# First chunk of a fused attention and feed-forward kernel: x loaded by tiles on two queues, two transposes reordered, one split over two PSUM banks

## The diff under test

Three things, all in chunk 0. The load of x is issued tile by tile, tiles 0 and 2 on SyncE's queue, tiles 1 and 3 on ScalarE's, in place of one half of two tiles on each; a half now waits for two loads. On TensorE the transposes of the second tile's probabilities stand ahead of the values of tile 2 instead of behind them. The fourth tile's four transposed blocks go to two PSUM banks, two blocks each, with a signal after each pair; ScalarE copies them in two pieces, and TensorE's attention product of that tile waits for each piece separately.

```diff
-        def load_x0(eng, h):
-            eng.dma_start(x_tok[:, h * 2 * D:(h + 1) * 2 * D].rearrange("p (j d) -> p j d", j=2),
-                          x_in[0, h * H:(h + 1) * H, :].rearrange("(j p) d -> p j d", p=P)
-                          ).then_inc(x0_loaded[h], 16)
+        def load_x0(eng, j):
+            eng.dma_start(x_tok[:, j * D:(j + 1) * D], x_in[0, j * P:(j + 1) * P, :]
+                          ).then_inc(x0_loaded[j // 2], 16)
...
             load_x0(sp, 0)
+            load_x0(sp, 2)
             sp.dma_start(dense_raw[:, DT * D:2 * DT * D], ov_in).then_inc(dense_loaded, 16)
...
                 first_sum_eps(1)
-                copy(pT0[:, TRI0[3]:TRI0[3] + 4 * P], pT0_bank[3][:, 0:4 * P], pT0_psum, 4, pT0_set[3])
+                copy(pT0[:, TRI0[3]:TRI0[3] + 2 * P], pT0_bank[3][:, 0:2 * P], pT0_psum, 4, pT0_set[3])
+                copy(pT0[:, TRI0[3] + 2 * P:TRI0[3] + 4 * P], main[3][:, 2 * P:4 * P], pT0_psum, 5,
+                     pT0_set[3])
...
             load_x0(act, 1)
+            load_x0(act, 3)
             act.dma_start(dense_raw[:, 0:DT * D], qk_in).then_inc(dense_loaded, 16)
...
-                dve.wait_ge(x0_loaded[0], 16)
+                dve.wait_ge(x0_loaded[0], 32)
                 norm_stats("x", 0, 0, x_tile)
                 add_eps("x", 0, 0)
-                dve.wait_ge(x0_loaded[1], 16)
+                dve.wait_ge(x0_loaded[1], 32)
...
             def first_probs_transposed(j):
                 pe.wait_ge(probs_set, j + 1)
                 for t in range(j + 1):
-                    last = pe.transpose(pT0_bank[j][:, t * P:(t + 1) * P],
+                    bank = main[3] if j == 3 and t >= 2 else pT0_bank[j]
+                    last = pe.transpose(bank[:, t * P:(t + 1) * P],
                                         probs0[:, TRI0[j] + t * P:TRI0[j] + (t + 1) * P], ident[:, :])
-                last.then_inc(pT0_psum, 1)
+                    if t == j or (j == 3 and t == 1):
+                        last.then_inc(pT0_psum, 1)
 
             def first_attend(j):
...
                 pe.wait_ge(pT0_set[j], 1)
                 for t in range(j + 1):
+                    if j == 3 and t == 2:
+                        pe.wait_ge(pT0_set[j], 2)
...
                 first_probs_transposed(0)
+                first_probs_transposed(1)
                 first_values(2)
-                first_probs_transposed(1)
                 first_attend(0)
                 first_attend(1)
```

## The computation

```python
def attn(x, qk, ov):                       # x: (8, 512, 256) float32
    scores = einsum('bsd,de,bte->bst', x, qk, x) / 16
    attn = softmax(where(causal, scores, -inf))
    return einsum('bst,btd,de->bse', attn, x, ov)

def ffn(x):                                # w1, w2, h1, h2, w3 ternary; s are scales per output feature
    h = silu(x @ w1.T * s1) * (x @ w2.T * s2)      # 256 -> 1024
    h = gelu(h @ h1.T * sh1)                       # 1024 -> 1024, exact gelu
    h = gelu(h @ h2.T * sh2)                       # 1024 -> 1024
    return h @ w3.T * s3                           # 1024 -> 256

x = x + layernorm(attn(layernorm(x), qk, ov))
x = x + layernorm(ffn(layernorm(x)))
```

## The kernel as it stood

| | us |
|---|---|
| median of 3 runs | 773.08 |
| profiled execution, its own time | 773.04 |
| its span in the trace | 771.2 |
| TensorE busy (PE) | 762.6 (99%) |
| VectorE busy (DVE) | 552.5 (72%) |
| ScalarE busy (ACT) | 382.6 (50%) |
| first x load issued, then landed | 0.75, then 3.87 |
| SyncE's queue spends on issuing one load of x | 0.44 |
| end of chunk 0's attention on TensorE | 28.30 |
| first product of the second feed-forward layer | 45.33 |

### One profiled run, no edit

The page is one execution under the profiler, slowest core; times in us unless marked ns, Lnnn a source line. Parts: engine busy times, 40 slices in busy tenths (PEclk is TensorE's granted clock), DMA queues, the critical chain, the costliest instruction groups (busy, mean ns, idle before and its releaser), DMA issues.

```text
span 771.2 us, 11019 instructions
## 1 busy us (share of the span) xinstructions
PE 762.6 (99%) x3932; PEld 653.3 (85%) x3932; DVE 552.5 (72%) x1363; ACT 382.6 (50%) x618; POOL 112.8 (15%) x134
## 2 busy tenths in 40 slices
PE   8999999999999999999999999999999999999997
PEld 7888888888888888888888888888888888888886
DVE  5897885858778686877868688595885958946114
ACT  5786534654445634556336463364634655345331
POOL 4753011201011010110201102011020100101001
PEclk9999999999999999999999999999999999999999
DMA  9910010110100000010000100001000010000000
GB/s 338 378 56 0 1 55 4 48 33 28 28 28 31 24 27 27 27 54 0 27 27 27 54 0 27 27 27 54 0 27 27 27 55 0 0 0 27 1 1 29
DMA packets 18296, 31.95 MB, mean 41 GB/s; under 512 B 2016, under 2 KB 13920, under 8 KB 16864
## 3 DMA queue, kind: packets, MB, share of 16 engines
q1 hardware_dynamic: 17424, 30.83, 11.2%
q10 hardware_dynamic: 848, 0.80, 0.4%
HBM read 27.41 MB, written 4.22 MB: 41 GB/s over the span
## 4 chain that ended last, share of the span: by engine, by line
PE 97%; DVE 2%; issue 0%; DMA 0%; POOL 0%; POOLq 0%; ACT 0%; DVEq 0%
PE main L1187 60%; PE main L1156 13%; PE side L1082 4%; PE side L1081 4%; PE side L1080 4%; PE side L1204 4%; PE main L1204 3%; PE main L1379 1%; PE side L1335 1%; PE main L1319 1%; PE side L1300 0%; PE side L1308 0%; DMA x_tok<-in_x 0%; PE side L1379 0%; PE main L1292 0%
## 5 line engine op out<-in xcount | busy, mean ns | idle before, releaser
L1187 PE MATMUL main<-hid_hi,w 128*128 128x512 f32 x1024 | 398.8, 389 | 0.0
L1187 PE MATMUL main<-hid_lo,w 128*128 128x512 f32 x1024 | 398.8, 389 | 0.0
L1187 PEld LDWEIGHTS main<-hid_lo,w 128*128 128x128 f32 x1024 | 192.3, 188 | 39.2
L1187 PEld LDWEIGHTS main<-hid_hi,w 128*128 128x128 f32 x1024 | 192.3, 188 | 39.1
L498 ACT ACTIVATE hid_new<-main,scales 128x512 f32<-128x512 f32 x128 | 88.2, 689 | 212.6 <-PE main L1187 212.4
L665 DVE TENSOR_TENSOR hid_lo<-hid_new,hid_hi 128x512 fp32r<-128x512 f32 x128 | 94.3, 737 | 117.8 <-ACT hid_hi L498 116.9
L1156 PE MATMUL main<-fT_lo,w 128*128 128x512 f32 x224 | 87.2, 389 | 0.0
L498 ACT ACTIVATE hid_hi<-main,scales 128x512 fp32r<-128x512 f32 x128 | 87.2, 681 | 0.0
L1156 PE MATMUL main<-fT_hi,w 128*128 128x512 f32 x224 | 87.2, 389 | 0.0
L747 DVE STREAM_TRANSPOSE turned<-probs 32x96 f32<-32x96 f32 (+1 forms) x224 | 75.4, 336 | 11.0 <-ACT probs L507 7.9
L471 ACT ACTIVATE gated<-main,scales 128x512 f32<-128x512 f32 x56 | 38.7, 690 | 75.1 <-PE main L1156 75.1
(11 more groups left out here) (162 smaller groups left out, 1102.8 us busy)
## 6 DMA issues: line engine op xcount, KB each, us to landing
w_raw<-in_h SPq DMA_DIRECT2D x8, 1024.0 KB, 20.0
x_feat<-in_xT SPq DMA_DIRECT2D x7, 512.0 KB, 3.7
x_rows<-rows_kept SPq DMA_DIRECT2D x7, 512.0 KB, 3.4
x_tok<-in_x SPq DMA_DIRECT2D x7, 512.0 KB, 3.8
out<-y_tok SPq DMA_DIRECT2D x7, 512.0 KB, 2.9
w_raw<-in_w SPq DMA_DIRECT2D x3, 1024.0 KB, 10.5
n_tok<-in_x SPq DMA_DIRECT2D x6, 512.0 KB, 3.8
resid<-in_x SPq DMA_DIRECT2D x1, 512.0 KB, 11.6
```

What stands on the lines that cost most here:

```text
L1187: last = pe.matmul(main[o % 4][:, :], w_tile(f"h{n}", k, o * P, P), x, start=start, stop=stop)
```

## On the chip

Change in run time: +0.35%.

The changed kernel takes 775.70 us (median of 11 runs, 773.26 to 777.63) against 772.98 us before (11 runs beside them, 772.65 to 773.28). The ratio is 1.0035, with a 95% interval of 1.0027 to 1.0043: it is slower by about 2.7 us. The spread is a part of the result: 4.4 us from the fastest to the slowest run, against 0.6 us before.

The account below looks back on a forecast made before the run. TensorE, busy in 99% of the span, was taken to bound the kernel. Gains of 0.05 + 0.3 = 0.35 us of 773.08 gave 772.7 us, range 771.9 to 773.3, within 0.2% at chance 0.93.

Parts of the forecast that it names:

- a sum of two small gains: Chunk 0: 0.05 us kept of the x load and second tile's transposes, plus 0.3 us from the fourth tile's split.
- The first half of x lands 0.3 us sooner: Load of x by tiles at the start: first half lands 0.3 us sooner, worth at most 0.2 us of TensorE's idling.
- Nothing else hangs on the load by tiles but x and the weight pieces: Load of x by tiles: left unstated; only x and a weight piece on SyncE's queue were considered, no other load priced.
- TensorE's speed is a constant: TensorE throughout: left unstated; the prediction gave no size or chance for a change of its speed.
- The second tile's earlier transposes meet a gate in ScalarE's order, and about 0.05 us remain: Before the third tile's transposes: ScalarE's sum at 19.31 waits for a weight piece, leaving 0.05 of 0.45 us won.
- The fourth tile's split wins about 0.3 us: Fourth tile's attention product: copying two blocks at a time removes 0.34 us of idling, less about 0.04 for ScalarE.
- The way to slower: one more issue ahead of the weights makes a weight piece 0.45 us late: SyncE's queue: 0.44 us issue delays the piece behind ScalarE's sum at 19.31; ends at 773.2 us; slower by over 0.2%: 0.03.

## Looking back

### Why the prediction was wrong

It said 772.7 us, within 0.2% of before, by a sum of two small gains. Measured were 775.70 us against 772.98, slower by 0.35%. The main cause is the load of x by tiles: with it alone the kernel before took 775.72 us, and with everything but it the changed kernel took 772.68. It costs through the second x load that each queue now issues first, which puts off the attention's own weights, ov and qk: with x left in halves and these two, and all behind them, merely issued 0.4 to 0.5 us later, the kernel before took 775.21 us.

- *The first half of x lands 0.3 us sooner.* Right: VectorE's statistics start at 3.57 instead of 3.97 us, TensorE's transposes at 6.48 instead of 6.88. Over all profiles they start at 3.57 to 3.68 us by tiles and at 3.92 to 4.29 by halves.
- *Nothing else hangs on the load by tiles but x and the weight pieces.* This step failed. The prediction never priced the loads between the two, ov and qk, and so put their delay at nothing without a reason. The second x load takes each queue about 0.4 us to issue, so the attention's own weights (ov and qk) are issued at 1.67 and 1.68 instead of 1.25 and 1.29. The traffic fell to 197 GB/s from 4 to 5 us (408 before), and qk was usable (ScalarE began to round it) at 9.38 instead of 5.71 us. ScalarE rounds qk ahead of its copy of the turned tokens, so TensorE idled 2.57 us before its first queries. The trace of before had the warning and also the reassurance: ScalarE's rounding of qk waited for that load even then (1.65 us), but 1.2 us lay between its end and the copy, so a delay of 0.4 us passed on one to one would have cost nothing.
- *TensorE's speed is a constant.* Unspoken, and wrong: after the idle time the granted clock fell from 1.00 to 0.50 for about 3.4 us, 1.69 us of loss in the profiled execution. Of the eleven runs of the changed kernel the seven from 775.66 us on have a mean granted clock of 0.995 to 0.997, and the four up to 774.26 us one of 0.998 to 1.000. With 9 more idle products for TensorE the clock stayed up and the time was 774.36 us although qk was late.
- *The second tile's earlier transposes meet a gate in ScalarE's order, and about 0.05 us remain.* The gate is that ScalarE computes the third tile's exponential only behind a sum over a weight piece. The size is borne out: without the load change the third tile's transposes started at 22.00 against 21.98 us, now after a wait of 0.28 us, and the fourth tile's turn started 0.04 us earlier. The reason given, a weight piece that lands late because DMA is saturated, is not: ScalarE's sum ahead of the gate then started at 19.38 us (19.31 before) without a wait for DMA, right behind ScalarE's own work. Nor does the gate stand still: in the changed kernel it moved with all the rest, and these transposes started at 26.13 us.
- *The fourth tile's split wins about 0.3 us.* The mechanism is right and the size a little low. With the load undone the wait of 0.34 us was gone and the product started 0.46 us earlier, 0.42 of it through the split. The median was 0.41 us under before (0.35 predicted), which the interval (0.9987 to 1.0006) does not tell from zero. In the profile of the changed kernel the same 0.4 us were won (14.99 us from the values to the fourth tile's product, 15.39 before), and the late qk hid them.
- *The way to slower: one more issue ahead of the weights makes a weight piece 0.45 us late.* The issue was the right suspect, but the victim was qk and the price was 2.7 us: in the profiled execution 0.39 us of later issue became 3.7 us of later landing.

Why 0.4 us of issue become 3.7 us of landing is partly settled. With the weights held back until ov and qk had landed, qk was usable at 6.79 us: about 2.6 us are the weights' competition. How they compete showed in the kernel before with the small load of the scales put ahead of qk: traffic was full and the two queues sent 89 and 88 packets in 2 us, the weights' four times as large, so qk got less than a quarter of the bytes. Of the other 1.1 us, 0.4 are the later issue itself. The last 0.7 go with a dip in traffic, which appeared with a later issue alone (209 GB/s from 3.5 to 4.0 us, 399 before). That the dip causes them is not shown by a run of its own. Why the DMA engines run short of work there is not shown either: moving qk to the weights' own queue, ahead of them, did not cure it (776.40 us, 229 GB/s from 3 to 6 us).

### What to carry to other kernels

An extra load on a queue is paid by everything that is issued behind it: list the loads that follow, find which of them an engine waits for soonest, and look at what starts to compete at that moment. A small load that must be early is exposed once a bulk stream with larger packets runs beside it. Swapping the order only chose the next victim (with qk and ov moved ahead of the second half of x, that half was late and the kernel took 776.64 us). Holding the bulk stream back until the small loads have landed made them early, but has its own price: the kernel took 773.91 us against 773.01 before, as the sums over the weights then came late. Where an engine's idle time can grow, add the price of a fallen clock, and take a spread of runs that grows, here from 0.6 to 4.4 us, as a sign that transfers race: it was 1.5 us with the clock kept up by more idle products, and 0.8 us with the weights held back.

### What was not expected of the hardware

- In the kernel before with one small load ahead of qk, two DMA queues shared the engines packet by packet, not byte by byte: 89 packets of 0.62 MB against 88 of 0.18 MB in 2 us.
- A later issue of 0.4 to 0.5 us at the start, with the same bytes to move, halved the DMA traffic for a while, with large spread: the kernel before with ov and qk so delayed took between 773.06 and 777.49 us.
- The clock does not fall after every pause of the same length. In the changed kernel an idle time of 2.57 us was followed by the lower clock, and so was one of 2.22 us in the kernel before with ov and qk delayed. In the kernel before with the scales ahead of qk TensorE idled 2.64 us, its next eight products still took 1.96 us and the granted clock stayed at 1.00; the three other runs of that kernel were slower (776.72 to 777.70 us) and have a lower mean clock, 0.996 against 0.998. The profiled execution:

```profile
11.15 1.96 PE L1300 MATMUL side<-xT,dense_raw 128*128 128x256 f32 x8 [2.64 <-ACT xT L544]
```
